# Scores from 32-row products with plain keys, and the softmax scaling applied after the value product

## What was changed

Scores become 16 products of 32 rows against plain keys, which need no zeroed layout, and score tile j then holds row group j of the four head groups. The probabilities stay unscaled. The reciprocal sums times the gate are spread to 32 columns a head on VectorE (`rwide`), transposed by TensorE (`sums_t`), copied by ScalarE (`rb`), and multiplied into the value product's output by VectorE. The rounding of the high part goes from VectorE to ScalarE, ahead of the last four exponentials. The exponentials count by groups of four.

```diff
...
-        sizes = {"qt": HG * T, "memt": HG * T, "vt": D, "xin": D, "k_bd": HP * HG * T}
-        arena = outer.enter_context(nc.sbuf_tensor("arena", [P, sum(sizes.values())], F32))
+        sizes = {"qt": HG * T, "memt": HG * T, "vt": D, "xin": D, "kt": HG * T}
+        arena = outer.enter_context(nc.sbuf_tensor("arena", [P, DC * GT + 2 * D + 2 * GT], F32))
         at = dict(zip(sizes, accumulate(sizes.values(), initial=0)))
         first = {n: arena[:, at[n]:at[n] + sizes[n]] for n in sizes}
         first = {"qt": first["qt"].rearrange("p (g t) -> p g t", t=T), "memt": first["memt"].rearrange("p (g t) -> p g t", t=T),
-                 "vt": first["vt"][0:T], "xin": first["xin"][0:T], "k_bd": first["k_bd"].rearrange("p (h f) -> p h f", h=HP)}
+                 "vt": first["vt"][0:T], "xin": first["xin"][0:T], "kt": first["kt"].rearrange("p (g t) -> p g t", t=T)}
...
-                sp.wait_ge(zero, 2)
                 sp.dma_start(first["qt"].rearrange("p g t -> p (g t)"), q_d[0]).then_inc(ld["qk"], DMA)
-                for h in range(HP):
-                    rows = slice(h * HD, (h + 1) * HD)
-                    sp.dma_start(first["k_bd"][rows, h, :], k_d[0][rows]).then_inc(ld["qk"], DMA)
+                sp.dma_start(first["kt"].rearrange("p g t -> p (g t)"), k_d[0]).then_inc(ld["qk"], DMA)
...
-                nc.gpsimd.memset(first["k_bd"], 0.0).then_inc(zero, 1)
...
+        rel = sb("rel", [T, HP, HG, T])
         sc = sb("sc", [T, NH, T])
         nmax = sb("nmax", [T, NH])
         sums = sb("sums", [T, NH])
         rsum = sb("rsum", [T, NH])
+        rwide = sb("rwide", [T, HG, HP, HD])
         pt = sb("pt", [T, NH, T])
         att = sb("att", [P, HG, T])
+        rb = sb("rb", [P, HG, T])
...
-                        sp.wait_ge(qk_ok, HG * b)
+                        sp.wait_ge(qk_ok, b)
                     sp.dma_start(qt[:].rearrange("p g t -> p (g t)"), row(q_d, b)).then_inc(ld_qk, DMA)
-                    for h in range(HP):
-                        rows = slice(h * HD, (h + 1) * HD)
-                        sp.dma_start(k_bd[rows, h, :], row(k_d, b)[rows]).then_inc(ld_qk, DMA)
+                    sp.dma_start(kt[:].rearrange("p g t -> p (g t)"), row(k_d, b)).then_inc(ld_qk, DMA)
 
                 def load_rel(b, groups=range(HG)):
                     if after(b, 1):
                         sp.wait_ge(add_ok, HG * b)
                     for n in groups:
                         heads = row(rel_d[n].rearrange("(h b) f -> b h f", b=B), b)
-                        sp.dma_start(rel[:, n * HP:(n + 1) * HP, :],
-                                     heads.rearrange("h (q k) -> q h k", q=T)).then_inc(ld_rel, DMA)
+                        sp.dma_start(rel[:, :, n, :], heads.rearrange("h (q k) -> q h k", q=T)).then_inc(ld_rel, DMA)
...
-                    b = i + 2
-                    if there(b):
-                        pool.wait_ge(rsum_ok, b + 1)
-                        for n in range(HG):
-                            h = slice(n * HP, (n + 1) * HP)
-                            nc.gpsimd.tensor_tensor(sc[:, h, :], sc[:, h, :],
-                                                    rsum[:, h].unsqueeze(2).to_broadcast([T, HP, T]),
-                                                    ALU.mult).then_inc(prob_ok, 1)
...
+                def att_split(b):
+                    act.wait_ge(sum_ok, b + 1)
+                    if after(b, 1):
+                        act.wait_ge(o_ok, b)
+                    nc.scalar.activation(att_hi[:], att[:], ACT.Copy).then_inc(ahi_ok, 1)
...
+                        act.wait_ge(rt_ok, b + 1)
+                        if after(b, 1):
+                            act.wait_ge(scaled_ok, b)
+                        nc.scalar.activation(rb[:].rearrange("p g t -> p (g t)"), p_pt[0][:, 0:HG * T],
+                                             ACT.Copy).then_inc(rtev_ok, 1)
...
-                        act.wait_ge(nmax_ok, b + 1)
+                        act.wait_ge(nmax_ok, 2 * (b + 1))
                         for h in range(NH):
+                            if h == NH - HG and there(b - 1):
+                                att_split(b - 1)
                             last = nc.scalar.activation(sc[:, h, :], sc[:, h, :], ACT.Exp, bias=nmax[:, h:h + 1],
                                                         scale=SCALE, accum_out=sums[:, h:h + 1])
-                        last.then_inc(exp_ok, 1)
+                            if h % HP == HP - 1:
+                                last.then_inc(exp_ok, 1)
+                    elif there(b - 1):
+                        att_split(b - 1)
...
                         dve.wait_ge(ld_rel, HG * DMA * (b + 1))
-                        for n in range(HG):
-                            h = slice(n * HP, (n + 1) * HP)
-                            dve.wait_ge(qk_ok, HG * b + n + 1)
+                        dve.wait_ge(qk_ok, b + 1)
+                        for n in range(HP):
                             if after(b, 1):
-                                dve.wait_ge(pt_ok, HG * (b - 1) + n + 1)
-                            nc.vector.tensor_tensor(sc[:, h, :].rearrange("q h k -> q (h k)"), p_s[n][0:T, 0:HP * T],
-                                                    rel[:, h, :].rearrange("q h k -> q (h k)"), ALU.add).then_inc(add_ok, 1)
+                                dve.wait_ge(pt_ok, HP * (b - 1) + n + 1)
+                            nc.vector.tensor_tensor(sc[:, n * HG:(n + 1) * HG, :].rearrange("q h k -> q (h k)"),
+                                                    p_s[n][0:T, 0:HG * T],
+                                                    rel[:, n].rearrange("q h k -> q (h k)"), ALU.add).then_inc(add_ok, 1)
                         dve.wait_ge(add_ok, HG * (b + 1))
-                        nc.vector.tensor_reduce(nmax[:], sc[:], axis=AX_X, op=ALU.max).then_inc(max_ok, 1)
-                        dve.wait_ge(max_ok, b + 1)
+                        nc.vector.tensor_reduce(nmax[:], sc[:], axis=AX_X, op=ALU.max).then_inc(nmax_ok, 1)
+                        dve.wait_ge(nmax_ok, 2 * b + 1)
                         nc.vector.tensor_scalar(nmax[:], nmax[:], -SCALE, None, ALU.mult).then_inc(nmax_ok, 1)
                     b = i
                     if there(b):
...
                         dve.wait_ge(pv_ok, b + 1)
+                        dve.wait_ge(rtev_ok, b + 1)
+                        nc.vector.tensor_tensor(att[:].rearrange("p g t -> p (g t)"), p_att[:, 0:HG * T],
+                                                rb[:].rearrange("p g t -> p (g t)"), ALU.mult).then_inc(scaled_ok, 1)
+                        dve.wait_ge(scaled_ok, b + 1)
                         dve.wait_ge(ld_mem, DMA * (b + 1))
-                        nc.vector.tensor_tensor(att[:].rearrange("p g t -> p (g t)"), p_att[:, 0:HG * T],
-                                                memt[:].rearrange("p g t -> p (g t)"), ALU.add).then_inc(sum_ok, 1)
-                        dve.wait_ge(sum_ok, b + 1)
+                        nc.vector.tensor_tensor(att[:], att[:], memt[:], ALU.add).then_inc(sum_ok, 1)
+                        dve.wait_ge(ahi_ok, b + 1)
                         if after(b, 1):
                             dve.wait_ge(o_ok, b)
-                        nc.vector.tensor_copy(att_hi[:], att[:]).then_inc(ahi_ok, 1)
-                        dve.wait_ge(ahi_ok, b + 1)
                         nc.vector.tensor_tensor(att_lo[:], att[:], f32(att_hi[:]), ALU.subtract).then_inc(alo_ok, 1)
                     b = i + 2
                     if there(b):
-                        dve.wait_ge(exp_ok, b + 1)
-                        nc.vector.reciprocal(rsum[:], sums[:]).then_inc(rec_ok, 1)
-                        dve.wait_ge(rec_ok, b + 1)
-                        nc.vector.tensor_scalar(rsum[:], rsum[:], gate[0:T, 2:3], None, ALU.mult).then_inc(rsum_ok, 1)
+                        dve.wait_ge(exp_ok, HG * (b + 1))
+                        if after(b, 1):
+                            dve.wait_ge(rt_ok, b)
+                        nc.vector.reciprocal(rsum[:], sums[:]).then_inc(rsum_ok, 1)
+                        dve.wait_ge(rsum_ok, 2 * b + 1)
+                        nc.vector.tensor_scalar(rwide[:], rsum[:].rearrange("q (j o) -> q o j", j=HP).unsqueeze(3).to_broadcast([T, HG, HP, HD]),
+                                                gate[0:T, 2:3], None, ALU.mult).then_inc(rsum_ok, 1)
...
                 def scores(b):
-                    pe.wait_ge(ld_qk, (1 + HP) * DMA * (b + 1))
+                    pe.wait_ge(ld_qk, 2 * DMA * (b + 1))
                     if after(b, 1):
-                        pe.wait_ge(add_ok, HG * b)
-                    for n in range(HG):
-                        if n == 0 and after(b, 4):
-                            pe.wait_ge(x2_ok, b - 3)
-                        if n == 1 and after(b, 2):
-                            pe.wait_ge(x1_ok, b - 1)
-                        if n >= 2 and after(b, 3):
```

(62 more changed lines are left out.)

## What the kernel has to compute

```python
scores = jnp.einsum('bhqd,bhkd->bhqk', q, k)                      # 16 heads of 32
scores = scores + jnp.einsum('bhqd,qkd->bhqk', q, rel_pos)
attn = jax.nn.softmax(scores / np.sqrt(HEAD_DIM), axis=-1)
local_ctx = jnp.einsum('bhqk,bhkd->bhqd', attn, v)
combined = gate * local_ctx + (1.0 - gate) * global_attn
out = combined.transpose(0, 2, 1, 3).reshape(b, s, D_MODEL) @ Wo.T + bo
x = x + out
h = gelu(layernorm(x) @ ctx.T);  x = x + h @ ctx                  # cross-attention, ctx is 722 x 512
x = x + experts(layernorm(x))
```

## The kernel as it stood

| what | value |
| --- | --- |
| median of three runs | 1867.83 us (1865.69 to 1879.41) |
| profiled execution: span | 1871.6 us (the profiled execution has no other time of its own) |
| busy PE, DVE, ACT, POOL, whole span | 91%, 62%, 43%, 31% |
| 515 to 1150 us (mixing): busy PE, DVE, ACT, POOL | 542, 532, 463, 474 of 635 us |
| the same stretch: granted clock, DMA share | 0.93, 0.73 |
| 1260 to 1871 us (experts): busy PE, clock | 597 of 611 us, 0.99 |

### Profiler output for the unedited kernel

One profiled execution on the slowest core, in us unless ns is written; L12 is line 12 of the kernel. 1 busy time (PEld: TensorE's weight loads), 2 busy tenths in 40 slices (PEclk: granted clock), 3 DMA queues, 4 the chain that ended last, 5 costly groups with the idle time before them and its releaser, 6 DMA issues. The chain is left out here.

```text
span 1871.6 us, 29514 instructions
## 1 busy us (share of the span) xinstructions
PE 1699.9 (91%) x9672; PEld 1495.1 (80%) x9672; DVE 1157.3 (62%) x1910; ACT 799.3 (43%) x2079; POOL 582.8 (31%) x395
## 2 busy tenths in 40 slices
PE   3999999999878888888888888789999999999997
PEld 3989888999746666666666666579999999999997
DVE  7887875111168888898788888755444535444432
ACT  3334332111167777777677776344222222222211
POOL 3000001000067778886777777522000000000000
PEclk9999998555579899998898999889999999999999
DMA  4545533643467677777676776433001010110010
GB/s 133 140 127 160 149 111 124 180 144 131 149 199 225 216 244 229 236 227 236 214 238 216 226 238 204 129 106 109 27 28 53 24 32 27 28 53 23 14 36 27
DMA packets 182814, 253.22 MB, mean 135 GB/s; under 512 B 78979, under 2 KB 107779, under 8 KB 182351
## 3 DMA queue, kind: packets, MB, share of 16 engines
q1 hardware_dynamic: 182734, 252.17, 43.8%
HBM read 185.77 MB, written 64.72 MB: 134 GB/s over the span
## 5 line engine op out<-in xcount | busy, mean ns | idle before, releaser
L1608 DVE TENSOR_TENSOR arena<-arena,p_pg 128x400 f32<-128x400 f32 x128 | 73.0, 570 | 318.1 <-ACT arena L1508 315.3
L1508 ACT ACTIVATE arena<-p_ph,p_b_col 128x400 f32<-128x400 f32 x128 | 76.2, 595 | 389.1 <-PE p_ph L55 387.3
L996 POOL TENSOR_TENSOR p_sc<-p_sc,p_rsum 100x400 f32<-100x400 f32 x128 | 150.6, 1205 | 230.9 <-DVE p_rsum L1147 230.9
L1040 ACT ACTIVATE p_sc<-p_sc,p_nmax 100x100 f32<-100x100 f32 x512 | 185.9, 365 | 40.2 <-DVE p_nmax L1097 40.2
L793 PE MATMUL p_pr<-p_rel,p_q_bd 128*128 128x100 f32 x800 | 187.8, 439 | 2.3 <-PEq L320 2.3
L793 PEld LDWEIGHTS p_pr<-p_rel,p_q_bd 128*128 128x128 f32 x800 | 187.6, 331 | 2.7 <-issue 2.7
L53 PE MATMUL p_pout<-p_hg_hi,p_w_lo 128*128 128x400 f32 x512 | 183.2, 358 | 0.9 <-DVE p_hg_lo L1614 0.8
L53 PE MATMUL p_ph<-p_xnt_hi,p_w_lo 128*128 128x400 f32 x512 | 178.0, 348 | 0.0
L54 PE MATMUL p_ph<-p_xnt_lo,p_w_hi 128*128 128x400 f32 x512 | 177.2, 346 | 0.0
L55 PE MATMUL p_ph<-p_xnt_hi,p_w_hi 128*128 128x400 f32 x512 | 177.2, 346 | 0.0
L55 PE MATMUL p_pout<-p_hg_hi,p_w_hi 128*128 128x400 f32 x512 | 176.3, 344 | 0.0
(11 more groups left out here) (233 smaller groups left out, 4277.7 us busy)
## 6 DMA issues: line engine op xcount, KB each, us to landing
p_ct_raw<-in_ctx_t SPq DMA_DIRECT2D x32, 1444.0 KB, 7.0
p_cn_raw<-in_ctx_n SPq DMA_DIRECT2D x32, 1280.0 KB
rel_scratch<-p_rs SPq DMA_DIRECT2D x40, 500.0 KB, 2.6
p_rel<-rel_scratch SPq DMA_DIRECT2D x128, 156.2 KB
p_w_raw<-in_w SPq DMA_DIRECT2D x32, 256.0 KB, 2.7
p_xt<-in_x SPq DMA_DIRECT2D x8, 800.0 KB
q_scratch<-p_q SPq DMA_DIRECT2D x8, 800.0 KB, 3.7
k_scratch<-p_k SPq DMA_DIRECT2D x8, 800.0 KB, 6.9
```

Of the source, the lines that this page charges most:

```text
L996: nc.gpsimd.tensor_tensor(sc[:, h, :], sc[:, h, :], rsum[:, h].unsqueeze(2).to_broadcast([T, HP, T]), ALU.mult).then_inc(prob_ok, 1)
L1040: last = nc.scalar.activation(sc[:, h, :], sc[:, h, :], ACT.Exp, bias=nmax[:, h:h + 1], scale=SCALE, accum_out=sums[:, h:h + 1])
L1508: nc.scalar.activation(h[:, f % 2, :], p_h[f % 2][:, 0:GT], ACT.Gelu, bias=b1_col[:, f:f + 1]).then_inc(gelu_ok, 1)
L1608: nc.vector.tensor_tensor(h[:, f % 2, :], h[:, f % 2, :], p_g[:, 0:GT], ALU.mult).then_inc(mul_ok, 1)
```

## A guess before measuring

TensorE, VectorE and ScalarE hand one element round, none full. Per step -0.4 +0.8 +0.57 +0.7 -1.3 +0.4 = +0.8 us at most, about 0.6 with part hidden; times 32 is +20 us: 1888 us, range 1835 to 1925.

## Timing with the edit

The kernel now needs 0.78% more time.

The changed kernel takes 1887.24 us (median of 14 runs, 1883.85 to 1889.44), the kernel before 1870.06 us in the same rounds. The ratio is 1.0078, 95% interval 1.0054 to 1.0103: slower by 0.8%. (One run of the kernel before, of 3977 us, was disturbed and stands outside the ratio.) The profiled execution has a span of 1882.1 us against 1871.6 us. The medians lie 17.2 us apart and the two traces 10.5 us: the changed kernel's trace is one of its shortest executions.

A forecast was written before the change was run, and what follows sets the result against it.

The forecast's parts named there:

- 0.6 us on each step: Mixing stage: net loss a step, +0.8 us at most with part hidden under VectorE's waits for GpSimd; times 32 is +20 us.
- within 1%: Whole kernel: the outcome of a time within 1% of the kernel before, chance 0.25.
- The scores reach little of the end: Mixing stage: 32-row scores save 2.1 us of TensorE a step, but only 0.4 us is gained at the end.
- the wait for the normalised row: After the scores: the transposes of x1 wait for this row, ready only right after the present scores, so little is gained.
- 0.4 us a step gained: Mixing stage: what a step gains from the cheaper scores, part of it from a GpSimd free for the reciprocal root.
- The transposes of the sums cost 0.8 us: TensorE, ahead of the down product: four transposes, 0.11 us each, after ScalarE's third copy, add 0.8 us a step in all.
- The multiply: VectorE, ahead of the sum: an added multiply, about as long as the row multiply, costs 0.57 us a step.
- the hand-overs: Between VectorE and ScalarE: two hand-overs, to ScalarE's rounding of 0.5 us and back, add 0.7 us a step.
- -1.3 given back: VectorE: its 2.16 us rounding, mostly waiting for GpSimd, goes; the sum inherits that wait, so about 1.3 us returns.
- ScalarE's delay leaves 0.4 us: ScalarE waits for the sum inside its exponentials; idle 2.6 us before the gelu copy absorbs most, 0.4 us a step left.

## Review

### Why the prediction was right, and which of its terms were not

**The whole.** The forecast was 1888 us, slower by 1.1%; measured were 1887.24 us, slower by 0.8% (0.5 to 1.0%). The sign, the range and the reason held: TensorE's saving does not reach the end, and the scaling adds links to the ring that sets the step. That the medians agree within 1 us is luck in good part. The forecast put 0.6 us on each step, 20 us in all; in the traces a step got 0.24 us longer, 7.3 us in all, and 3.0 us came in the filling of the pipeline, which the forecast left out. Of the chances, "within 1%", where the result fell, had the smallest, 0.25.

**The main cause.** The moved scaling put 0.85 us a step on TensorE's path to the next residual sum and 0.23 us behind it, while the cheaper scores took off 0.52 us, on a path that until then did not set the pace. The steps form a ring: VectorE's first residual sum (x1, after the projection), its second one (x2, after the down product), the low part of the attention output, the projection, and x1 again. Two paths meet at x2: TensorE's (transposes, down product) and VectorE's (score sums, maximum, low parts). Means of 29 steps, us after x1:

| kernel | time, ratio to before | down product ends | VectorE's part done | x2 starts |
| --- | --- | --- | --- | --- |
| before | 1 | 9.36 | 9.74 | 9.73 |
| 32-row scores alone | 1.0047 | 8.84 | 9.76 | 9.68 |
| scaling and rounding moved, old scores | 1.0135 | 10.42 | 9.66 | 10.66 |
| the whole change | 1.0078 | 9.69 | 9.43 | 9.85 |
| scores alone, half of GpSimd's subtraction left out | 0.9923 | 8.78 | 8.65 | 8.92 |

The scores shorten TensorE's path by 0.5 us, and in the kernel before that path is not the later one. The reciprocal sums' transposes and the wait ahead of them put 0.85 us on it (8.84 to 9.69), which makes it the later one: TensorE arrives last in 27 of 29 steps of the changed kernel and in none of the kernel before. Net x2 starts 0.12 us later and the way from x2 to the low part takes 0.23 us more; the projection takes 0.12 us less in this pair of traces, so a step is 0.24 us longer. Over the 31 steps from the first x1 to the last that makes 7.3 us, the larger part of the traced loss of 10.5 us, and 3.0 us are filling: there VectorE waits 3.9 us for ScalarE's rounding, which stands behind twelve exponentials. With the rounding back on VectorE the first x1 came 4.3 us earlier. With the scores put back to the old form the kernel took 1894.0 us, 7 us more, so they are worth something only because the scaling has made TensorE late.

**The scores reach little of the end: right, for a reason half seen.** The prediction named the wait for the normalised row, and it came, 0.68 us a step in the changed kernel. It counted 0.4 us a step gained. On TensorE's path 0.52 us were gained, at the meeting point 0.05. The reason that it missed is GpSimd: VectorE's scaling of 16 maxima, 0.17 us by itself, took 0.34 us before, 0.81 with the scores alone and 0.89 in the changed kernel, for it ends only when GpSimd's 4.9 us subtraction, its first of a step, does. An experiment shows it: with half of that subtraction left out, the scaling took 0.17 us, x2 started 0.76 us earlier and the scores alone took 1856.1 us in place of 1877.3. (Also the saving itself was put a little low, at 2.1 us of TensorE: 3.2 us became 0.9.) The Trainium skill, "SBUF — State Buffer", section "SBUF: two separate sides", says that VectorE in a two-port mode or with two SBUF inputs and GpSimd hold a shared port pair in turn, each for a whole instruction. For two SBUF inputs it says so of a GpSimd instruction that reads SBUF, and it lists casts and scalings among those that can enter a two-port mode. The trace agrees for the sum of two SBUF inputs (2.29 us in place of 0.58), the cast (2.17) and the small scaling.

**The transposes of the sums cost 0.8 us: right on their path, 0.85 us.** Moved behind the down product, they let it end 0.82 us earlier. Added up as a term of the step they were too much, since TensorE's path had 0.4 us to spare. That is the step that failed in form: the sum added one path's terms where two paths end together, and a maximum had to be taken.

**The multiply and the hand-overs, +0.57 and +0.7, and -1.3 given back: the net was mis-sized.** The forecast net was -0.03 us, measured was +0.23. VectorE's rounding (2.17 us) and low part (1.52) went; a multiply of 0.56, a sum of 2.29 (0.56 before), an idle 0.60 and a low part of 0.95 came: 4.25 us against 4.40. The wait did pass to the sum, as forecast: with most of GpSimd's second subtraction of a step, the one for the context, left out the sum took 0.58 us and the kernel 1841.8 us. And with the rounding back on VectorE the kernel took 1887.9 us, so the change of engine itself is near neutral in the steps, because VectorE has to wait for GpSimd either way: x2 to low part took 7.51 us in place of 7.43.

**ScalarE's delay leaves 0.4 us: wrong, it left nothing.** Its wait for the sum is 3.2 us a step, and its last gelu copy ended 1.20 us after x1 against 1.17. The idle time of 2.6 us before that copy absorbed it all. Only the filling paid for ScalarE's place in the chain, once.

**The clock was left out.** The projection runs after TensorE's longest idle time (2.8 us before, 2.9 after). In all kernels traced it takes 3.2 to 3.3 us from the ready low part to x1 in some steps, with a granted clock of 1.00, and 4.4 to 5.7 us in the others, with 0.50 to 0.68. One step of the changed kernel:

```profile
812.28 0.45 PE L53 MATMUL p_po<-p_wo_hi,p_att_lo 128*100 128x512 f32 x1 [3.42 <-DVE p_att_lo L1147]
812.56 0.39 PE L54 MATMUL p_po<-p_wo_lo,p_att_hi 128*100 128x512 f32 x1
812.79 0.40 PE L55 MATMUL p_po<-p_wo_hi,p_att_hi 128*100 128x512 f32 x1
...
814.39 0.63 PE L54 MATMUL p_po<-p_wo_lo,p_att_hi 128*100 128x512 f32 x1
814.82 0.63 PE L55 MATMUL p_po<-p_wo_hi,p_att_hi 128*100 128x512 f32 x1
```

After an idle 3.4 us the products start 0.23 us apart and then 0.43: the engine is at 2.4 GHz, then at 1.2 GHz (granted clock 1.00 from 806 to 812 us, 0.72 of full speed from 812 to 818 us). Means of 29 steps, us:

| kernel | projection | steps with it over 4 us | rest of the step |
| --- | --- | --- | --- |
| before | 4.20 | 15 | 16.92 |
| 32-row scores alone | 4.35 | 18 | 16.80 |
| scaling and rounding moved, old scores | 3.88 | 12 | 17.75 |
| the whole change | 4.08 | 15 | 17.28 |
| the whole change, rounding back on VectorE | 4.24 | 18 | 17.45 |
| the whole change, sums' transposes behind the down product | 4.74 | 23 | 16.89 |
| the whole change, most of GpSimd's second subtraction left out | 3.38 | 2 | 16.68 |
| scores alone, half of GpSimd's first subtraction left out | 4.80 | 29 | 15.75 |

Before and after, 15 of 29 steps were so, and this pair of traces was spared. Where the sums' transposes stood behind the down product, the 0.4 us won in the rest of a step became a loss of 4 us: 1891.0 us. The length of the wait does not decide it alone: all 29 steps were at the low clock behind waits of 2.25 us on average (half of GpSimd's first subtraction left out), 15 of 29 behind 2.9 us (the whole change). The Trainium skill, "TensorE: Matmul & The Clock Gate", section "HAM oscillation — how this bites in real kernels", describes a loop in which each wait drops the engine to the half clock, so that the products behind it start there. The trace agrees that the low clock follows the wait, but in the step shown the first products still run at full clock; where the projection took 5.7 us, with a granted clock of 0.50 all through, they start at the low one.

**Open.** Single traces do not cover the whole difference of the medians. The kernel with the scores alone was 0.5% slower by its times, while its profiled execution (1870.0 us), the shortest of its ten, is no longer than that of before (1871.6 us). The granted clock of the timed executions points to the projection's clock as the rest: 0.903 to 0.909 for the scores alone and 0.908 to 0.916 for the whole change, against 0.908 to 0.922 for the kernel before in the rounds of the experiments, whose executions of over 1870 us have 0.908 to 0.914 and whose shorter ones 0.914 to 0.922. That is an argument and not shown step by step. Nor was it tried what puts the clock's fall into the projection in one step and not in the next. The four multiplies taken off GpSimd and the fewer loads of keys were not tried by themselves.

### What to carry to other kernels

List the paths that meet at the instruction that releases the next step, with the time at which each arrives, and put every term of a change on its own path; only the later arrival counts. A small instruction whose mean is several times its own work shows who holds that path: here 0.17 us of scaling took 0.81, since it ended with another engine's 4.9 us. Work taken off an engine that waits anyway buys idle time, and on TensorE that can cost clock in the products behind the wait. So before a gain or a loss is put down to a path, take out what the clock did: with most of GpSimd's second subtraction left out, 0.7 of the 1.3 us gained a step were clock.

### What the runs showed of the hardware

- VectorE's casts, its sums with two SBUF inputs and a small scaling were stretched by a GpSimd subtraction that had begun before them, and ended with it or later: a 128x400 sum took 2.29 us beside one and 0.58 us without, a 128x400 cast 2.17 us and, in the filling with GpSimd idle, 0.37 us, a 100x16 scaling 0.81 to 0.89 us and 0.17 us. The maximum over 100x1600 (1.82 us) and the sums of PSUM and SBUF (0.57 us) took the same in every kernel, also beside GpSimd. Such a wait stands in the busy time of the instruction, not in its idle time.
- Sixteen fp32 products of 32 rows by 100 columns, in four row groups into four banks, took 0.9 us together; four 128-row products of 400 columns took 3.2 us (79.5 us busy in 25 steps).
- Less work for TensorE went with a lower granted clock: with 32-row scores in place of 128-row ones it fell from 0.916 to 0.906 (means of the timed executions) in the kernel before and from 0.919 to 0.911 in the changed one, and the steps with a slow projection rose from 15 to 18 and from 12 to 15 of 29.
- The order of the same work did too: with the sums' transposes moved behind the down product the granted clock fell from 0.94 to 0.90 over the stage, the projection took 0.66 us a step longer, and the other two stretches only 0.40 us less.
